# A one-core mixture-of-experts kernel: other engine orders, 12 fewer idle products at the start, and the late semaphore first in its group of waits

**Trace summary.** How to read it: one execution, slowest core, us unless ns; L and a number is a source line. 1 busy time by engine, 2 the same in 40 slices (tenths; PEclk the granted TensorE clock), 3 DMA queues, 4 the chain that set the end, 5 groups by cost and what they waited for, 6 DMA issues and landing times.

```text
span 283.1 us, 6964 instructions
## 1 busy us (share of the span) xinstructions
PE 268.2 (95%) x1991; PEld 236.1 (83%) x1991; DVE 222.9 (79%) x830; ACT 203.3 (72%) x444; POOL 156.1 (55%) x175
## 2 busy tenths in 40 slices
PE   8998999989899999999999999999999969989994
PEld 5675577657799999999999999997998858968983
DVE  3898798998577673664455499995998999999996
ACT  2797359434546579556655667999998979999994
POOL 2100277777777776777777757565367742320420
PEclk9999999999999999999999999999999999999999
DMA  6993072135831124233343564223612855522733
GB/s 187 298 383 145 9 196 63 47 95 113 273 106 48 56 89 156 69 87 104 105 113 97 177 214 109 75 76 81 246 33 69 165 187 123 157 52 76 178 121 111
DMA packets 31397, 36.04 MB, mean 127 GB/s; under 512 B 4840, under 2 KB 24562, under 8 KB 31104
## 3 DMA queue, kind: packets, MB, share of 16 engines
q1 hardware_dynamic: 27040, 27.13, 34.1%
q0 software_dynamic: 4320, 8.47, 9.1%
HBM read 22.97 MB, written 14.12 MB: 131 GB/s over the span
## 4 chain that ended last, share of the span: by engine, by line
PE 72%; DVE 11%; ACT 8%; issue 3%; DMA 3%; SPq 1%; POOL 1%; ACTq 0%; DVEq 0%; POOLq 0%
PE PS L615 21%; PE PS L623 10%; PE PS L586 5%; PE PS L717 4%; PE PS L546 3%; PE PS L540 3%; PE PS L556 3%; PE PS L601 3%; PE PS L474 2%; PE PS L514 2%; PE PS L706 2%; PE PS L563 2%; PE PS L650 2%; DMA XS<-xs_scratch 2%; DVE XA L1150 2%
## 5 line engine op out<-in xcount | busy, mean ns | idle before, releaser
L2526 POOL DMA_INDIRECT yc_scratch<-YS,XS x71 | 72.7, 1024 | 35.7 <-ACT YS L2064 19.1
L615 PE MATMUL PS<-XG,XT 128*128 128x128 f32 x568 | 71.2, 276 | 0.8 <-DVE HHE L1377 0.4
L615 PEld LDWEIGHTS PS<-XG,XT 128*128 128x128 f32 x568 | 67.0, 192 | 2.2 <-issue 2.1
L1389 DVE COPY XT<-WE 128x512 f32 x71 | 30.8, 440 | 27.7 <-PE PS L615 26.2
L2501 POOL DMA_INDIRECT xs_scratch<-XA,POS x32 | 31.7, 992 | 25.0 <-issue 24.6
L2057 ACT ACTIVATE EP<-PS 128x256 f32<-128x256 f32 x71 | 26.7, 389 | 23.6 <-PE PS L615 19.2
L623 PE MATMUL PS<-WE,HHE 128*128 x284 | 40.3, 278 | 0.1
L2501 POOL DMA_INDIRECT xs_scratch<-XB,POS x32 | 31.7, 991 | 9.8 <-issue 9.5
L623 PEld LDWEIGHTS PS<-WE,HHE 128*128 128x128 f32 x284 | 35.7, 192 | 1.5 <-issue 1.1
L1377 DVE TENSOR_TENSOR HHE<-EP,PS 128x256 f32<-128x256 f32 x71 | 28.9, 414 | 3.6 <-ACT EP L2057 2.1
L2064 ACT ACTIVATE YS<-PS,XS 128x128 f32<-128x128 f32 x71 | 25.7, 374 | 2.3 <-PE PS L623 1.2
(11 more groups left out here) (230 smaller groups left out, 581.3 us busy)
## 6 DMA issues: line engine op xcount, KB each, us to landing
XS<-xs_scratch SPq DMA_DIRECT2D x71, 65.0 KB
XB<-yc_scratch SPq DMA_DIRECT2D x8, 512.0 KB, 4.6
WE<-in_we SPq DMA_DIRECT2D x1, 3072.0 KB, 15.4
S<-wf_scratch SPq DMA_DIRECT2D x7, 257.0 KB, 2.9
X<-in_x SPq DMA_DIRECT2D x7, 256.0 KB, 4.9
out<-X SPq DMA_DIRECT2D x7, 256.0 KB, 2.4
XB<-wf_scratch SPq DMA_DIRECT2D x6, 257.0 KB, 3.3
yc_scratch<-YS,XS POOLq DMA_INDIRECT x71, 2.4
```

The costliest lines, as they stand in the source:

```text
L615: m = e.matmul(PS[k][:, f * 128:(f + 1) * 128], WC[:, u % 4, f * 128:(f + 1) * 128], XG[:, g % 2, j * 128:(j + 1) * 128], start=True, stop ...
L1389: e.tensor_copy(WC[:, u % 4, :], WE[:, bass.ds(reg[u // 4][u % 4], 512)]).then_inc(s_wc, 1)
L2526: e.indirect_dma_start(out=yc, out_offset=bass.IndirectOffsetOnAxis(ap=XS[:, g % 4, j, 128:129].bitcast(U32), axis=0), in_=YS[:, u % 8, :] ...
```

**Old kernel.**

| | us |
|---|---|
| median of 3 runs | 285.57 |
| lowest and highest | 284.17, 285.62 |
| the profiled execution's own time | 284.93 |
| its span in the profile | 283.1 |
| PE busy | 268.2 (95%) |
| DVE busy | 222.9 (79%) |
| ACT busy | 203.3 (72%) |
| POOL busy | 156.1 (55%) |

**Reference program.**

```python
x = L0_attn_x
xn = _layernorm(x)
s = attention(xn)              # f = xn W + b; softmax(f f' + distance) f, per batch of 256
g = silu(shared_ffn(xn) + top2_of_8_experts(xn))
x = x + s * g
xn = _layernorm(x)
s = token_statistics_attention(xn)   # 16 heads of 8, softmax over the rows
g = silu(xn + 0.3 * (expert_ffn(xn) @ Wo + bo))   # one expert per batch of 512, by argmax
x = x + s * g
```

**Modification.** Five things change in the code.

1. The lists of all five engines have another order. The calls are the same ones, with other PSUM banks.
2. `WARM` is 17 instead of 32, and `WARM // 5`, which is 3, products more stand behind the first transpose.
3. DVE normalises the first half of chunk 0 ahead of the second half's statistics.
4. Six helpers write their waits in another order, the one expected last standing first: `scores` on DVE, and `up`, `scores`, `mix`, `gate` and `ff_up` on ACT.
5. On SP, `copy_w1` moves ahead of `store_b`, `load_w2` behind `fetch(4)`, one `expert1` ahead of `collect(6)`, and `store(6)` to the end.

```diff
-WARM = 32
+WARM = 17
...
 (SP)
+            copy_w1()
             store_b()
-            copy_w1()
             ends()
-            load_w2()
             fetch(0)
...
             fetch(4)
+            load_w2()
             fetch(5)
...
             expert1(4)
+            expert1(5)
             collect(6)
             collect(7)
-            expert1(5)
...
             store(5)
-            store(6)
             storeh(0)
             storeh(1)
+            store(6)
...
 (PE)
                 m.then_inc(p_xth, 1)
+                if h == 0:
+                    warm(WARM // 5)
...
             warm(WARM)
             turn_h(0, 0)
-            turn_h(1, 1)
-            features(0, 2)
+            features(0, 1)
+            turn_h(1, 2)
             features(1, 3)
...
 (DVE)
             def scores(b, kp):
                 k = b % 2
+                if b >= 2:
+                    e.wait_ge(s_ex, b - 1)
                 e.wait_ge(p_sc, b + 1)
...
-                elif b >= 2:
-                    e.wait_ge(s_ex, b - 1)
...
 (ACT)
             def up(j, k):
+                e.wait_ge(p_g, j + 1)
                 if j >= 3:
                     e.wait_ge(s_hh, j - 2)
-                e.wait_ge(p_g, j + 1)
...
             def scores(b):
                 k = b % 2
+                e.wait_ge(s_shift, b + 1)
...
-                e.wait_ge(s_shift, b + 1)
...
             def mix(b, k):
-                e.wait_ge(p_mix, b + 1)
                 e.wait_ge(s_su, b + 1)
+                e.wait_ge(p_mix, b + 1)
...
             def gate(u, k):
+                e.wait_ge(p_ge, u + 1)
...
-                e.wait_ge(p_ge, u + 1)
...
             def ff_up(b, k):
+                e.wait_ge(p_fu, b + 1)
...
-                e.wait_ge(p_fu, b + 1)
```

More of the change, by code:

```diff
@@ L459, in _ @@
             expert1(15)
+            store(1)
             store(2)
@@ L746, in _ @@
             up(0, 7)
[L747 to L810, removed]
@@ new lines, in _ @@
+            features(3, 6)
+            gate(2, 7, s_hh, 1)
+            turn_in(2, 1)
+            up(2, 5, s_sg, 2)
+            gate(3, 0, s_hh, 2)
+            features(4, 4, s_f, 3)
+            turn_in(3, 6, s_f, 4)
+            features(5, 1)
+            down(0, 7, s_sg, 3)
+            features(6, 6)
+            turn_in(4, 4, s_f, 5)
+            features(7, 1, s_f, 6)
+            up(3, 0, s_sg, 4)
+            gate(4, 5, s_hh, 3)
+            turn_f(1, 7, s_sh, 1)
+            up(4, 6, s_f, 7)
@@ new lines, in _ @@
+            gate(5, 4, s_xt, 4)
+            gate(6, 5, s_sg, 5)
+            ranks(0, 7, s_ft, 2)
+            features(8, 4, s_sg, 6)
+            up(5, 0, s_hh, 4)
+            down(1, 5, s_sg, 7)
+            turn_f(2, 7, s_places, 1)
+            gate(7, 1, s_f, 8)
+            gate(8, 5, s_sh, 2)
+            up(6, 6, s_hh, 5)
+            features(9, 7, s_ft, 3)
+            down(2, 1, s_sg, 8)
+            turn_in(5, 0)
+            up(7, 4, s_f, 9)
+            turn_in(6, 5, s_sg, 9)
+            gate(9, 1, s_sh, 3)
@@ new lines, in _ @@
+            turn_in(7, 0, s_xt, 5)
+            features(10, 5, s_xt, 6)
+            features(11, 6, s_hh, 7)
+            up(8, 7, s_f, 10)
+            fuse_b(4, s_hh, 8)
+            features(12, 5, s_f, 11)
+            features(13, 1, s_sg, 10)
+            up(9, 0, s_xt, 7)
+            features(14, 6, s_f, 12)
+            features(15, 7, s_hh, 9)
+            down(3, 5, s_f, 13)
+            gate(10, 1, s_f, 14)
+            up(10, 4, s_fb, 1)
+            gate(11, 6, s_f, 15)
+            up(11, 7, s_f, 16)
@@ L1909, in _ @@
+            attention(3)
+            ff_out(1, 6)
+            center(5, 5)
             gate_s(6)
@@ new lines, in _ @@
+            gated(4)
+            gate(61, 2)
+            squares(2, 5)
+            keep(2, 5)
+            turn_x(16, 1)
+            gated(5)
+            down_e(58, 3)
+            down_e(59, 4)
+            gate(62, 7)
+            gate(63, 0)
+            turn_x(17, 1)
+            down_e(60, 2)
+            root1(3)
+            down_e(61, 3)
+            gate(64, 4)
+            down_e(62, 7)
+            gate(65, 1)
+            gate(66, 0)
+            sel_exp(0)
+            turn1(3, 6)
@@ new lines, in _ @@
+            down_e(63, 2)
+            down_e(64, 7)
+            gate(67, 3)
+            down_e(65, 0)
+            down_e(66, 6)
+            gate(68, 4)
+            gate(69, 1)
+            squares(3, 2)
+            keep(3, 2)
+            gate(70, 7)
+            down_e(67, 0)
+            soft(1)
+            down_e(68, 6)
+            soft(2)
+            root1(4)
+            down_e(69, 2)
+            down_e(70, 5)
+            root1(5)
+            ff_up(0, 4)
+            ff_up(1, 1)
```

1704 lines of the change are left out of this document (840 added, 864 removed).

**Predicted.** PE's list was taken as the kernel's length nearly everywhere, with ACT's chain also counting at the end. Terms 0.9 + 0.5 + 1.5 + 0 + 0.5 = 3.4 us gave 281.5 profiled, 282.2 median; range 279.0 to 286.2.

**Outcome.** Run time went down by 0.94%.

The changed kernel has a median of 283.51 us over 13 runs (281.10 to 285.30), the kernel before, run beside it, 285.55 us over 13 (284.17 to 287.16). The ratio is 0.9906, 95% interval 0.9877 to 0.9935: 0.94% **faster**, 2.7 us by the ratio, 2.0 by the medians. That is past the 0.5% that the prediction took as the least change to be told from none. The profiled execution took 283.61 us, where I had 281.5 for it; its span is 281.7.

What follows compares the result with a forecast made beforehand.

Steps and rivals of the forecast that it cites:

- The start: Kernel start: fewer idle products, first half normalised first; first gate at about 8.5 us, not 9.39; gain 0.9, between 0 and 2.56.
- The late wait first: ACT, 20 to 50 us: table loads start sooner, against two added loads; net gain 0.5 us, between -1.8 and +2.0.
- The first exponentials: Around 72 to 76 us: ACT's load runs under DVE's step, reads issued before W2; gain 1.5 us, between 0 and 2.6.
- the five reads ahead of W2: SP's list: five reads issued before W2, so the units' products can fill PE; part of the 1.5 us.
- The experts' stage: 110 to 190 us: same products in another order; no gain, within the 0.08 us PE leaves open.
- The second layer: 230 us to the end: fewer table loads against a larger last store; net gain 0.5 us, between -1.0 and +2.5.
- my own criterion: Forecast counts as wrong if, among other signs, last expert product to the end takes longer than before.
- The range: Whole kernel, for 8 in 10: 279.0 us up to 286.2, over both rivals without a change.
- PE's clock rises later: Start: new gaps keep PE's clock low until 14.0 us, 2.8 us lost, 285.0, no change; chance 0.12.
- Only the start is won: Whole kernel: waits hidden elsewhere, added loads cancel moved ones, DVE binds the end; 284.7 us, no change; chance 0.13.
- collect(6) waits for PE: SP, second layer: collect(6) behind expert1(5) issued 6.8 us later; 287.7 us, slower; chance 0.15.
- its own "against": Second layer: PE's new list puts ff_out(0) ahead of the transpose of chunk 5; no size given.

Runs made afterwards that it cites:

- the start alone: Kernel before with only its start changed (17 idle products, 3 more behind the first transpose, first half normalised first): 284.94 us, ratio 0.9993.
- the old waits in the new lists: Changed kernel with the waits of the six helpers back in the old order: 284.07 us, ratio 0.9942.
- the waits alone: Kernel before with the six helpers' waits in the new order and nothing else: 283.89 us, ratio 0.9955.
- the run with the additions first: Changed kernel with POOL's add_bias(0) and add_bias(1) ahead of its last two scatters: 283.43 us, ratio 0.9922.
- the new order with 32 idle products: Changed kernel with 32 idle products ahead of the first transpose again and 3 behind it: 283.98 us, ratio 0.997.

**Why the prediction was right, point by point.**

The sign held, and the first 104 us went somewhat better than worked out. The last 50 did not.

**The start, 0.9.** Right against the one trace, 1.16 us, and too high against the kernel's runs, 0.2 to 0.5 us with the start alone, which are not clear of nothing. The steps for the new start held (17 products ended by 4.95, a first gate at 8.2 to 8.6 against a forecast 8.5). The step that failed is the 9.39 it was subtracted from: I took the clock's moment of one execution, 6.84 us, for the kernel's own.

**The late wait first, 0.5 net.** Too low. In place the two loads gave 0.86 + 0.52 = 1.4 us with the old lists. In the changed kernel PE's time without work from 20 to 50 us fell by 1.09, but with the old waits in the new lists it falls as much, so there the order is enough and the waits add nothing. The size is near, and the mechanism that I named is not needed for it. Against them I had set part of 2.57 us for two added loads. ACT is busy 21.22 of 30 us there and PE is never without work: they cost nothing that the traces show. That they stand under cover was in my text, and I still charged for them.

**The first exponentials, 1.5.** 1.29 + 0.31 us in place with the waits alone, 1.25 less without work in the changed kernel. The size was right, one of its two reasons wrong: the load's wait gives it all, the five reads ahead of W2 nothing.

**The experts' stage, nothing.** 79.77 busy of 80 against 79.92.

**The second layer, +0.5.** Wrong in sign, and my own criterion says so: from the last expert product to the end it is 64.05 us (281.7 - 217.65) instead of 59.95, of which about 1 us is products that the new list has moved behind that mark. From the last mix on, 2.1 us of gain are lost. Of these 0.5 are lost up to PE's last product: on that way PE is without work for 0.75 us less in all, and the clock takes 1.2 to 1.7. Two steps failed there. I summed PE's time without work and took each microsecond once, at the price of itself. But here 1.17 + 0.34 + 0.22 us of standing still were followed by 3.4 us at half the clock, another 1.2 to 1.7 us. And I had not looked at what DVE's long steps at 226.8 to 229.7 us in the trace of before were held by: POOL's copies and additions. The new lists moved them from one step of DVE to another.

A third step failed at the very end, where I had the two loads saved as worth more than what they cost. PE's last product is 3.0 us sooner, ACT's last silu ends 2.6 sooner, DVE's last step 1.9 and the span 1.4. So behind PE's last product the new end loses 1.6 us: 0.4 up to the silu, 0.7 for DVE, which now has 2.8 us of work behind the silu instead of 2.0, and 0.4 for the store, where I had reckoned with 0.8 for the store and nothing for DVE. No run has the end of the lists by itself, so this is read from the traces: from PE's last product to the end it is 3.6 to 3.7 us in the four with the old lists and 4.9 to 5.3 in the ten with the new ones.

**The range.** Its lower bound is not the sum that it names: 282.2 - 1.66 - 1.1 - 1.0, half of what the end leaves, is 278.4 and not 279.0. The result lies far from either.

**The rivals.** *PE's clock rises later* looked for the loss at the right engine and the wrong end. The rise was at 6.84 us before; in traces of the new start it was between 4.1 and 7.2, never behind the first gate. The Trainium skill ("TensorE: Matmul & The Clock Gate", Part 1: The HAM clock gate) has the moment differ from run to run; the traces now agree, 4.6, 5.8 and 6.8 us with the same start. The same page (HAM oscillation — how this bites in real kernels) has a kernel whose waits drop the clock in every round; the trace at 225 to 233 us agrees in that the clock fell behind waits of PE, here once. I had cited the page for the start alone. *Only the start is won* fell: the waits gave 1.3 us by themselves. *collect(6) waits for PE* fell as its own "against" had it.

**What to carry to other kernels.**

Where a table load or another slow preparation stands ahead of an instruction, look which wait it inherits, and give it the one that is done first; the gain is the time that the load can run under the late one, and it is found by PE's idle rows in place. Where a list ends on another engine, count that engine's work behind the last wait as well: here 0.7 us of DVE took part of what two table loads had given. Before summing time won, look for the next long stop of TensorE: a kernel can lose its clock there, and then the stop costs more than its own length, here 1.2 to 1.7 us more. When a small DVE step takes microseconds, look at POOL's timeline over it, and move POOL's step under DVE steps that it doesn't hold: here those that read PSUM, or a single tensor in SBUF for a statistic, a reciprocal or a reduction.

**What the runs showed of the hardware.**

**POOL's addition held some DVE steps and not others.** A step of 0.15 us on two operands in SBUF took 2.77 under two additions of POOL of 1.2 us each, issued back to back, and ended with the second, so it did not get in between them. (It is shown from 222.01 on, 0.42 us ahead of the first addition; POOL's spans are rough.) A normalising step of 0.34 took 2.78 in the run with the additions first, and in the changed kernel DVE's sum of two tensors in SBUF (L1560) took 1.67 instead of 0.68 at 269.50, under one addition. The Trainium skill ("SBUF — State Buffer", SBUF: two separate sides) calls the port pair of the two engines an exclusive lock, held for the whole instruction; the traces agree, 2.77 us for 0.15.

Steps with an operand in PSUM kept their 0.41 to 0.42 us under the same additions. So did steps that lie in SBUF alone but read one tensor only: in the fourteen traces, from 200 us on, 142 statistics, reciprocals and reductions (L1141, L1144, L1149, L1491, L1493 of the changed kernel, for the most part) lay at least 0.1 us under an addition, and none took longer than elsewhere (0.28 us for a statistic, 0.21 for a reduction, 0.18 for a reciprocal).

**The clock's fall.** It lasted about 3.4 us in the changed kernel (229.4 to 232.8), after PE had stood still three times between 225.2 and 228.5, 1.73 us together, and as long with the waits alone (227.7 to 231.1), after one stop of 2.16 us. Stops as long don't always bring it. The kernel before stood still 2.27 us up to 229.80 in its trace and kept its clock; over 66 runs it lost it in 19. And the trace of the new order with 32 idle products has the changed kernel's three stops to 0.01 us, at 228.04, 228.76 and 230.14, and no fall:

```profile
225.00:230.00 5.00, 3.41 (x24) 1.00 0.51 134
230.00:235.00 5.00, 4.86 (x30) 1.00 0.60 207
```

Why one run falls and the next doesn't, no run here settles.

**The clock's rise.** The row of idle products begins at 1.32 us in every trace, and PE went on at the lower clock until 4.1 us in one and 7.2 in another.
